# Two orders changed in the first batch of a two-layer attention kernel: value-row loads ahead of the last ternary piece, key copies between rotary swaps

## The chip, the cores and the metric

The kernel runs on one core of one Trainium2 chip. The metric is the device time of one execution in microseconds, the median of the runs; traces come from one further execution under the profiler.

## What is computed

Two layers, each a gated sum of an attention and a feed-forward branch, on x of shape (4, 512, 256) in float32:

```
xn = layernorm(x)
s = attention0(xn)   # 16 query heads, 4 key heads, width 128, rotary, value width 16,
                     # key j allowed for query i if i-64 < j <= i, or j < 32 and j <= i-64
g = silu(ffn0(xn))   # weights in bf16, ternary per group of 64: clip(round(w/mean|w|),-1,1)*mean|w|;
                     # silu(gate)*up, rms norm, projection
x = x + s*g
xn = layernorm(x)
s = attention1(xn)   # 16 heads of width 16, full, over (2, 256)-shaped blocks by the reshape
g = silu(ffn1(xn))   # float16 inputs, exact gelu
x = x + s*g
```

## The kernel before

One program, one stream of instructions for each engine, ordered by hand and tied by semaphores. A batch of 512 tokens is a pass of the loop `for b in range(B)`; each pass does layer 0 and then layer 1, and prepares the next batch's layer norm, transposes and first rotary tiles at its end. The first batch carries extra work: the ternary weights (six pieces of 128 x 1024, `TERN_ORDER`) are made on chip, one after another, between its attention steps.

**Layer 0's attention** runs in 16 units u (4 key heads g, 4 tiles of 128 queries t). A key head's group is five rotary tiles r = 5g to 5g+4, the keys first and then four query heads. For each tile PE makes the product (`rope_job`, line 923), DVE multiplies by the cosine out of PSUM (`times_cos`, 1408), ScalarE copies the two halves swapped (`swap`, 741 and 743), and the sine product and the sum follow: on DVE for the first five tiles of the first batch (1415, 1421), on Pool (GpSimd) otherwise (`rotate`, 599 and 603). The sum increments rope_done. The tiles of group g+1 are made during group g's units (`rope_at`: two at its first unit, two at its second, one at its third).

Tile t = 0 of a group reads keys from kT. Tiles 1 to 3 read kW, the keys laid out in 12 windows: four ScalarE copies of 128x384 by `key_windows` (lines 753 and 755), which increment kw_ready; PE's `scores0` waits for them at t = 1 and for rope_done 5(g+1) at t = 0. At step s PE's order is `scores0(s)`, rotary tiles, the feed-forward jobs, `turn_probs0(s-1)` (969), `attend0(s-2)` (983), then a ternary piece's transposes (`turn_weights`, 895 and 896) in some steps. `attend0` of unit 1 waits for vw_loaded. ScalarE copies turned probabilities out of PSUM (`first_blocks`, 766) and turned weights (707). DVE masks and takes the maximum (`mask_and_max`, 1427).

**The values.** V0 is stored to the DRAM tensor v_rows (line 500) and read back in windows to VW by four loads (507 three times, 509 once), 272 bytes a row, all in SP's queue. **The weights of rotary tiles** (wrope, five buffers) come through SP's queue too; the load of tile r waits until the cosine product of tile r-5 is done. **The ternary pieces** are loaded by `load_piece(n)` (524) in the same queue. The rooms are shared: piece 5 uses the room of piece 2 in wpT, so its load waits for tern_act 7, which is the first ScalarE operation (line 690) of `prepare(2)`. `prepare` converts, takes the magnitude and the sign (690, 692, 693); `prepare(1)` stands ahead of the first batch's steps, `prepare(2)` at the end of step 1, `prepare(5)` at the end of step 9 (`PREPARED`). DVE's `scales` and `quantise` (1312 to 1332) follow, two operations a step.

ScalarE's order at the start is: ternary piece 0, the transposed rows' copies, swaps 0 to 4 (`front(0)`), `prepare(1)`, a copy at 806, then at step 0 `key_windows(0, 0)`, swaps 5 and 6, and the exponentials of unit 0.

Of the kernel before, what the change touches and what calls it, by code (L numbers as in the profile page):

```python
# [10 lines left out]
ACT = mybir.ActivationFunctionType  # L11
AX = mybir.AxisListType

P = 128
B, SEQ, DIM = 4, 512, 256
TT = SEQ // P
# [5 lines left out]
WIN, FRONT = 64, 32  # L22
SCALE0 = 1.0 / float(np.sqrt(np.float32(DQK)))
QT = 32
NT = P // QT
SPAN = WIN + QT
NWIN = (TT - 1) * NT
# [122 lines left out]
def build(nc, A, out):  # L150
    ctx = ExitStack()
    with ctx:
# [78 lines left out]
        kW = cut(KW_AT, NWIN, P)  # L231
# [85 lines left out]
        s_full = sig("s_full", L0S + L1S)  # L317
# [147 lines left out]
        def _(sp):  # L465
# [87 lines left out]
            for b in range(B):  # L553
                for r in range(5, 5 * NKV):
                    load_wrope(b, r)
                    if r == 9:
                        store_values(b)
                    if r == 10:
                        load_windows(b)
                    if b and r == 11:  # L560
                        for t in range(TT):
                            store(b - 1, t)
                    if b == 0 and r == 9:
                        load_piece(5)
                if b == 0:
                    for n in range(N_F):
                        load_ffn1(n)
                if 0 < b < B - 1:
                    load_x(b + 1)
                for r in range(5) if b + 1 < B else ():  # L570
                    load_wrope(b + 1, r)
                for half in range(2):
                    spill(b, half)
                    deal(sp, b, 1 + half, range(2) if half else range(1))
                    deal(sp, b, 3 * half, range(2))
                if b == 0:
                    load_x(1)
                for g in range(1, NG):
                    if g >= 2:
                        sp.wait_ge(t_full.sem, t_full.at(b, L0T + 4 * GH * (g - 1)))  # L580
                    for part in range(2):
                        max_rows(sp, b, g, part)
# [89 lines left out]
        def _(act):  # L672
# [70 lines left out]
                nc.scalar.activation(sw[64:128, r % 2, :], src[0:64, :], ACT.Copy)\  # L743
                    .then_inc(swap_done.sem, 1)

            def key_windows(b, g):
                act.wait_ge(rope_done.sem, rope_done.at(b, 5 * g + 1))
                if g:
                    act.wait_ge(s_full.sem, s_full.at(b, TT * g))
                keys = kT[:, g % 2, :]  # L750
                for k in range(SPAN // QT):
                    src = keys[:, WIN + k * QT:WIN + k * QT + NWIN * QT].rearrange("p (n j) -> p n j", j=QT)
                    nc.scalar.activation(kW[:, :, k * QT:(k + 1) * QT], src, ACT.Copy).then_inc(kw_ready.sem, 1)
                front = keys[:, 0:FRONT].unsqueeze(1).broadcast_to([P, NWIN, FRONT])
                nc.scalar.activation(kW[:, :, SPAN:P], front, ACT.Copy).then_inc(kw_ready.sem, 1)  # L755

            def exps(b, u):
                for i in range(NT):
# [36 lines left out]
            def front(b):  # L795
                xnT_copies(b)
                for r in range(5):
                    swap(b, r)

            front(0)  # L800
            for b in range(B):

                if b == 0:
# [2 lines left out]
                    nc.scalar.activation(bo_bc[:, :], bo_bc[:, :], ACT.Copy, scale=0.5).then_inc(bo_halved, 1)  # L806
                for s in range(NKV * TT + 1):
                    if s < NKV * TT:
                        if s % TT == 0:
                            key_windows(b, s // TT)  # L810
                        for r in rope_at(s) if s == 0 else ():
                            swap(b, r)
                        exps(b, s)
                        for r in rope_at(s) if s else ():
                            swap(b, r)
                        for kind, i in ffn_at(b, s):
                            if kind == "gate":
                                half_tanh(b, i)
# [909 lines left out]
```

## Time and profile before

| what | value |
|---|---|
| median of 3 runs | 818.72 us (818.72 to 818.73) |
| the profiled execution | 823.13 us, of which the span 821.3 us |
| PE, DVE, ScalarE, Pool busy, share of the span | 94%, 74%, 58%, 36% |
| mean granted clock of PE | 0.985 of full (2.4 GHz) |
| chain that ended last, by engine | PE 68%, issue 11%, DVE 10%, ACT 4%, DMA 3% |

Times are microseconds from the span's start unless marked ns. ACT is ScalarE, SPq the queue that SyncE issues. A line of the timeline gives start, duration, engine, source line, operation, output and input, a count, and in brackets the idle time before it and what ended it. Rows that merge several instructions (x2, x8) give the time from the first start to the last end, so merged rows of one engine can overlap. Profiled and unprofiled times are compared each with its own kind.

### The profile page before, as it was taken

Reading aid. Unit: us, or ns where it says so; the run is one execution under the profiler, and the core shown is the slowest. Engines: PE = TensorE matmul, PEld = TensorE weight load, DVE = VectorE, ACT = ScalarE, POOL = GpSimd, SP = SyncE. Lnnn points to the kernel's source line nnn. Section 1 sums busy time; section 2 is a strip of 40 time slices with the busy share of each in tenths; the row PEclk is TensorE's granted clock in tenths of the full one; section 3 lists DMA queues with packets and bytes.
Section 4 is the critical chain, followed back from the end, with each engine's and each line's share of the span. In section 5 each row is a group of like instructions: output and inputs, shape, how many; then the busy total and the mean of one; then the engine's idle time right before and its main releaser. Section 6 shows DMA issues by size and latency. Waiting matters only on the chain.

```text
span 821.3 us, 13360 instructions
## 1 busy us (share of the span) xinstructions
PE 771.0 (94%) x4656; PEld 476.8 (58%) x4656; DVE 607.8 (74%) x1632; ACT 474.4 (58%) x968; POOL 299.4 (36%) x255
## 2 busy tenths in 40 slices
PE   4869879989999999999999999999999999999996
PEld 2546568736446667856436667865445666774543
DVE  6949877758857677888957678687967667677862
ACT  3769764443777664143796775133696776233483
POOL 1348861122008885002006886001103888100201
PEclk9979989999999999999999999999999999999999
DMA  9131002184003120057002210028101300017400
GB/s 296 62 85 52 1 27 84 52 233 103 3 11 102 35 63 1 1 159 201 3 2 63 75 59 14 1 102 235 26 2 37 88 27 1 1 48 216 98 3 26
DMA packets 56818, 55.37 MB, mean 67 GB/s; under 512 B 14256, under 2 KB 43312, under 8 KB 56752
## 3 DMA queue, kind: packets, MB, share of 16 engines
q1 hardware_dynamic: 52768, 49.63, 21.3%
q10 hardware_dynamic: 3664, 3.84, 1.7%
q0 software_dynamic: 320, 1.05, 0.4%
q8 instruction: 37, 0.61, 0.3%
q14 instruction: 29, 0.24, 0.1%
HBM read 39.00 MB, written 15.24 MB: 66 GB/s over the span
## 4 chain that ended last, share of the span: by engine, by line
PE 68%; issue 11%; DVE 10%; ACT 4%; DMA 3%; POOL 2%; SPq 1%; ACTq 0%; POOLq 0%; DVEq 0%
PE bank L923 14%; PE bank L1034 7%; PE bank L958 6%; PE bank L1241 5%; PE bank L1225 5%; PE bank L1020 5%; PE bank L1136 4%; PE bank L1164 4%; PE bank L1208 3%; PE bank L1001 3%; PE bank L969 3%; PE bank L1213 2%; PE bank L983 2%; DVE mx L1597 1%; ACT region L760 1%
## 5 line engine op out<-in xcount | busy, mean ns | idle before, releaser
L1597 DVE TENSOR_REDUCE mx<-bank 128x1 f32<-128x512 f32 x256 | 161.1, 683 | 29.0 <-PE bank L1164 24.3
L603 POOL TENSOR_TENSOR region<-region 128x512 f32<-128x512 f32 x75 | 99.8, 1330 | 148.0 <-DVE region L1415 143.3
L923 PE MATMUL bank<-xnT,wrope 128*128 128x512 f32 x320 | 147.2, 603 | 3.3 <-ACT xnT L730 1.2
L875 ACT ACTIVATE region<-bank 128x512 f32<-128x512 f32 x256 | 132.9, 602 | 25.5 <-PE bank L1213 24.0
L760 ACT ACTIVATE region<-region,nb 128x128 f32<-128x128 f32 x256 | 81.5, 390 | 54.6 <-DVE nb L1427 54.3
L599 POOL TENSOR_TENSOR region<-region,sin_sb 128x512 f32<-128x512 f32 x60 | 84.5, 1408 | 41.7 <-ACT region L743 41.1
L923 PEld LDWEIGHTS bank<-xnT,wrope 128*128 128x128 f32 x320 | 58.7, 194 | 65.6 <-issue 61.5
L632 POOL TENSOR_TENSOR region<-region,bo_bc 128x256 f32<-128x256 f32 x16 | 11.7, 729 | 205.4 <-DVE region L1476 205.4
L1408 DVE TENSOR_TENSOR region<-bank,cos_sb 128x512 f32<-128x512 f32 x80 | 54.3, 686 | 36.5 <-PE bank L923 36.1
L741 ACT ACTIVATE region<-bank 64x512 f32<-64x512 f32 x80 | 47.6, 595 | 52.1 <-DVE region L1408 41.4
L958 PE MATMUL bank<-region 128*128 128x128 f32 x512 | 74.2, 290 | 1.6 <-ACT region L755 1.6
L958 PEld LDWEIGHTS bank<-region 128*128 128x128 f32 x512 | 63.8, 196 | 13.6 <-issue 10.5
L1225 PE MATMUL bank<-region,V 128*17 128x512 f32 x512 | 67.4, 598 | 0.7 <-ACT region L875 0.7
L1208 PE MATMUL bank<-Qp,Kp 64*128 64x512 f32 x256 | 61.4, 430 | 0.4
L1034 PE MATMUL bank<-wpT,H 128*128 128x256 f32 x256 | 58.6, 382 | 0.0
L1453 DVE STREAM_TRANSPOSE o_turned<-bank 128x512 f32<-128x512 f32 x32 | 22.7, 711 | 44.7 <-PE bank L1225 42.5
L1433 DVE COPY region<-bank 128x512 f32<-128x512 f32 x48 | 33.0, 687 | 30.5 <-PE bank L969 30.5
L1034 PEld LDWEIGHTS bank<-wpT,H 128*128 128x128 f32 x256 | 47.7, 190 | 6.8 <-issue 0.8
L1164 PE MATMUL bank<-Kp,Qp 64*128 64x512 f32 x192 | 50.1, 476 | 1.5 <-DMA Kp<-scratch 1.2
L1136 PE MATMUL bank<-region,w0T 128*128 128x512 f16 x192 | 46.9, 388 | 2.7 <-ACT H L850 2.7
L1020 PE MATMUL bank<-xnT_hi,wguT 128*128 128x512 f32 x128 | 49.0, 464 | 0.3 <-DVE th L1438 0.3
L1427 DVE CUSTOM_DVE_ANT_0 region<-bank,mask_rest 128x128 f32<-128x128 f32 x192 | 44.0, 283 | 5.9 <-PE bank L958 5.7
(144 smaller groups left out, 1347.7 us busy)
## 6 DMA issues: line engine op xcount, KB each, us to landing
wrope<-in_wrope SPq DMA_DIRECT2D x80, 128.0 KB, 2.2
scratch<-region SPq DMA_DIRECT2D x16, 512.0 KB, 5.2
Qp<-scratch SPq DMA_DIRECT2D x56, 128.0 KB, 3.6
Kp<-scratch SPq DMA_DIRECT2D x56, 128.0 KB, 3.9
scratch<-region SPq DMA_DIRECT2D x16, 256.0 KB, 5.6
X<-in_x SPq DMA_DIRECT2D x4, 512.0 KB, 4.1
out<-X SPq DMA_DIRECT2D x16, 128.0 KB, 2.0
VW<-v_rows SPq DMA_DIRECT2D x16, 102.0 KB, 2.8
```

The source lines that it names most:

```text
L599: nc.gpsimd.tensor_tensor(sw[:, r % 2, :], sw[:, r % 2, :], sin_sb[:, :], ALU.mult)\
L603: nc.gpsimd.tensor_tensor(dst, dst, tiles(sw[:, r % 2, :], i), ALU.add)\
L760: nc.scalar.activation(Sm[:, u % 2, i, :], Sm[:, u % 2, i, :], ACT.Exp, bias=nb0[:, u % 2, i:i + 1], scale=-1.0)\
L875: nc.scalar.activation(P1[:, n % 8, :], turned_bank(n)[:, :], ACT.Exp, scale=SCALE1)\
L923: mm = nc.tensor.matmul(misc(b, name)[:, 0:width], lhs(c), xnT[:, c, :], start=(c == 0), stop=(c == DC - 1))
L958: mm = nc.tensor.matmul(s_bank[u % 2][:, i * P:(i + 1) * P], q, keys, start=True, stop=True)
L1020: mm = nc.tensor.matmul(misc(b, name)[:, :], wguT[:, c, col:col + P], part[:, c, :], start=(n == 0), stop=(n == 2 * DC - 1))
L1034: mm = nc.tensor.matmul(misc(b, ("proj", t))[:, 0:DIM], H[:, c, t * P:(t + 1) * P], wpT[:, c, :], start=(c == 0), stop=(c == HC - 1))
L1164: nc.tensor.matmul(scores_bank(m)[:, :], Qp[rows, 2 * g + hp, t * P:(t + 1) * P], Kp[rows, 2 * g + hp, :], start=True, stop=True)\
L1208: nc.tensor.matmul(turned_bank(n)[:, :], Kp[rows, 2 * g + hp, keys], Qp[rows, 2 * g + hp, :], start=True, stop=False)
L1225: mm = nc.tensor.matmul(o_bank[h * SLOT:h * SLOT + DVE1, :], V1[:, k, GH * g + h, :], P1[:, n % 8, :], start=(k == 0), stop=(k == TT - 1))
L1597: nc.vector.tensor_reduce(mx1[:, g % 2, column:column + 1], scores_bank(m)[:, :], AX.X, ALU.max)\
```

## The change

Two edits, both in the first batch. In SP's queue the load of ternary piece 5 moves from behind the load of rotary tile 9's weights to behind that of tile 14's, and so behind the four VW loads, which follow tile 10's. On ScalarE the four key copies of group 0 in batch 0 leave the head of step 0: one goes between swaps 2 and 3, one between swaps 3 and 4, and two follow swap 4, ahead of `prepare(1)`. For other groups and batches `key_window` is called four times in a row at the place of `key_windows`, with the same waits.

```diff
-                    if b == 0 and r == 9:
+                    if b == 0 and r == 14:
                         load_piece(5)
...
-            def key_windows(b, g):
-                act.wait_ge(rope_done.sem, rope_done.at(b, 5 * g + 1))
-                if g:
-                    act.wait_ge(s_full.sem, s_full.at(b, TT * g))
+            def key_window(b, g, k):
+                if k == 0:
+                    act.wait_ge(rope_done.sem, rope_done.at(b, 5 * g + 1))
+                    if g:
+                        act.wait_ge(s_full.sem, s_full.at(b, TT * g))
                 keys = kT[:, g % 2, :]
-                for k in range(SPAN // QT):
+                if k < SPAN // QT:
                     src = keys[:, WIN + k * QT:WIN + k * QT + NWIN * QT].rearrange("p (n j) -> p n j", j=QT)
-                    nc.scalar.activation(kW[:, :, k * QT:(k + 1) * QT], src, ACT.Copy).then_inc(kw_ready.sem, 1)
-                front = keys[:, 0:FRONT].unsqueeze(1).broadcast_to([P, NWIN, FRONT])
-                nc.scalar.activation(kW[:, :, SPAN:P], front, ACT.Copy).then_inc(kw_ready.sem, 1)
+                    dst = kW[:, :, k * QT:(k + 1) * QT]
+                else:
+                    src = keys[:, 0:FRONT].unsqueeze(1).broadcast_to([P, NWIN, FRONT])
+                    dst = kW[:, :, SPAN:P]
+                nc.scalar.activation(dst, src, ACT.Copy).then_inc(kw_ready.sem, 1)
...
-            front(0)
+            xnT_copies(0)
+            for r in range(5):
+                if r >= 3:
+                    key_window(0, 0, r - 3)
+                swap(0, r)
+            for k in range(2, TT):
+                key_window(0, 0, k)
             for b in range(B):
...
-                        if s % TT == 0:
-                            key_windows(b, s // TT)
+                        for k in range(TT) if s % TT == 0 and (b or s) else ():
+                            key_window(b, s // TT, k)
```

## Rows read from the trace of the kernel before

**Rows 1.** The page: busy us, share of the span and instructions of each engine.
```profile
PE 771.0 (94%) x4656; PEld 476.8 (58%) x4656; DVE 607.8 (74%) x1632; ACT 474.4 (58%) x968; POOL 299.4 (36%) x255
```
**Rows 2.** Waits of PE, 25 to 110 us: total us, times, longest.
```profile
PE bank L983 <- DMA VW<-v_rows: 5.1, 1, 5.1
```
**Rows 3.** Timeline of SP's queue: start, duration (us) of issues.
```profile
27.21 0.37 SPq L500 DMA_DIRECT2D v_rows<-V  x1
43.62 0.34 SPq L524 DMA_DIRECT2D wpT<-in_wp  x1
...
44.49 3.24 SPq L507 DMA_DIRECT2D VW<-v_rows  x3
47.77 0.47 SPq L509 DMA_DIRECT2D VW<-v_rows  x1
```
**Rows 4.** Waits of SP's queue, 0 to 60 us.
```profile
SPq L524 <- ACT w0T L690: 17.8, 2, 16.0
```
**Rows 5.** Timeline of ScalarE.
```profile
23.63 0.59 ACT L741 ACTIVATE region<-bank 64x512 f32<-64x512 f32 x1 [0.72 <-DVE region L1408]
...
26.79 1.06 ACT L690 ACTIVATE w0T<-th 128x1024 bf16<-128x1024 f32 x1
...
30.10 1.33 ACT L753 ACTIVATE region<-region 128x384 f32<-128x384 f32 x3
31.34 0.51 ACT L755 ACTIVATE region<-region 128x384 f32<-128x384 f32 x1
31.87 0.59 ACT L741 ACTIVATE region<-bank 64x512 f32<-64x512 f32 x1
...
48.06 0.60 ACT L766 ACTIVATE region<-bank 128x512 f32<-128x512 f32 x1
...
97.32 1.05 ACT L690 ACTIVATE w0T<-wpT 128x1024 bf16<-128x1024 f32 x1
```
**Rows 6.** Timeline of PE, steps 3 to 5.
```profile
46.85 0.66 PE L969 MATMUL bank<-ident,region 128*128 128x128 f32 x4 [1.83 <-ACT region L760]
...
52.58 0.63 PE L983 MATMUL bank<-region,VW 128*17 128x128 f32 x8 [5.08 <-DMA VW<-v_rows]
...
54.83 2.02 PE L958 MATMUL bank<-region 128*128 128x128 f32 x8
56.64 4.26 PE L923 MATMUL bank<-xnT,wrope 128*128 128x512 f32 x8
...
62.54 1.16 PE L958 MATMUL bank<-region 128*128 128x128 f32 x8
63.54 3.60 PE L923 MATMUL bank<-xnT,wrope 128*128 128x512 f32 x8
```
**Rows 7.** Timeline of DVE.
```profile
30.29 1.28 DVE L1408 TENSOR_TENSOR region<-bank,cos_sb 128x512 f32<-128x512 f32 x2
...
33.57 0.88 DVE L1314 TENSOR_SCALAR H<-H 128x16 bf16<-128x16 f32 x1
...
46.92 0.17 DVE L1314 TENSOR_SCALAR H<-H 128x16 bf16<-128x16 f32 x1
...
56.88 0.29 DVE L1427 CUSTOM_DVE_ANT_0 region<-bank,mask_first 128x128 f32<-128x128 f32 x1 [6.01 <-PE bank L958]
```
**Rows 8.** Windows: length, busy PE, PEld, DVE, ACT, POOL, granted clock, DMA share, GB/s.
```profile
47.50:48.50 1.00, 0.01 (x1) 0.00 (x0) 1.00 (x7) 0.98 (x2) 0.39 (x1) 0.61 0.95 200
...
57.50:58.50 1.00, 1.00 (x3) 0.52 (x2) 0.32 (x4) 1.00 (x4) 0.00 (x0) 0.77 0.00 0
...
70.00:80.00 10.00, 9.08 (x59) 6.51 (x57) 9.79 (x21) 8.54 (x15) 9.77 (x7) 1.00 0.15 43
```
**Rows 9.** Timeline of Pool (GpSimd).
```profile
33.16 1.26 POOL L599 TENSOR_TENSOR region<-region,sin_sb 128x512 f32<-128x512 f32 x1 [21.03 <-ACT region L743]
34.50 2.35 POOL L603 TENSOR_TENSOR region<-region 128x512 f32<-128x512 f32 x1
...
50.40 1.58 POOL L603 TENSOR_TENSOR region<-region 128x512 f32<-128x512 f32 x1
```

## The prediction

> **What bounds the kernel now.** The page comes first: PE is busy 94% of the span [rows 1], so a gain has to come out of one of PE's pauses, or out of what PE's order waits on. The waits of PE in the stretch that the change touches (the first batch, 25 to 110 us) come next: the longest is one of 5.1 us at line 983, the attention over the windowed values, for the load of VW [rows 2]. The SP queue's timeline says why VW is late. The value rows were stored at 27.21, but the next issue is that of the last ternary piece at 43.62, and the four window loads run behind it from 44.49 to 48.24 [rows 3]. The queue's own waits put 16.0 us of this on ScalarE's conversion of an earlier piece (line 690), whose room in wpT the last piece takes [rows 4]. So one queue holds a load that PE needs at unit 3 behind a load that nobody needs before 97.32 [rows 5].
>
> What is late next if VW is not is read from PE's own timeline [rows 6]: the turned probabilities of unit 2 at 46.85, the windowed attention at 52.58, sixteen weight transposes behind it, and the scores of unit 4 at 54.83. DVE stands 6.01 us idle for those scores [rows 7]; after them it has almost no pause (9.79 of the 10 us from 70 to 80) [rows 8], and what follows moves with them. **The scores of unit 4 are therefore the point at which I measure the gain.** They need three things: PE's order ahead of them, room in the banks, and the tenth rotary tile (rope_done 10).
>
> **The change part by part.**
>
> 1. Piece 5 goes from behind tile 9 to behind tile 14 in SP's queue. What it is moved past: the load of wrope 10, the four VW loads and wrope 11 to 14. Wrope 10 waits for the cosine product of tile 5, the first of two products of 0.64 us from 30.29 [rows 7], so it goes at about 31.0, and VW is issued from about 31.5 to 35.2 (it took 44.49 to 48.24) [rows 3]. The last load took from 47.77 to PE's start at 52.58, so 4.8 us [rows 3, 6]; VW is then there at about 40, and the wait of 5.1 us has no cause left. The piece itself waits, behind wrope 14, for the cosine product of tile 9 (unit 2's, between 41 and 44 us), so I expect its issue at some 43 to 44.5, about where it is now (43.62 [rows 3]); its reader starts at 97.32 [rows 5]. Cost: nothing, under a cover of some 45 us. Wrope 15 and later wait for products that come later still.
>
> 2. What is late behind the VW wait. The same attention (unit 1 of the windowed values, in PE's order at step 3) also needs ScalarE's copy at line 766, 48.06 + 0.60 = 48.66 [rows 5]. So not 5.1 but 52.58 - 48.66 = 3.9 us can go here. Then attention and transposes take 54.83 - 52.58 = 2.25 us at the half clock and end at 50.9. Then rope_done 10: Pool's last sum of the group runs 50.40 + 1.58 = 51.98 [rows 9]. It does not hang on VW: Pool waits there for ScalarE's swap. **Moving the load alone is so worth 54.83 - 51.98 = 2.85 us,** and the sum of tile 9 is what comes last in its place.
>
> 3. The key copies. Today ScalarE makes four of them in a row from 30.10, and the next swap starts at 31.87: 1.77 us [rows 5]. Two of them move ahead of swaps 3 and 4. There ScalarE pauses 0.72 us for the cosine product (23.63; the swap of tile 4 shows the same 0.72) and a copy lasts 0.51 with a spacing of 0.41 [rows 5]. So both fit, with 0.2 us left, and rope_done 1, which the first waits for, is the sum of tile 0, three tiles back in DVE's order. The other two, 0.41 and 0.53 us of spacing, stay ahead of the ternary preparation at 26.79 [rows 5] and push it by 0.94. Its reader on DVE is the reduction ahead of 33.57, which starts at 32.3, 2.4 us after the preparation is done now: covered. Net on ScalarE: 1.77 - 0.94 = 0.83 us earlier for the swap of tile 5; it cannot start before the cosine product is done, 30.97, and would start at 31.04. Does this reach tile 9? Pool's product of tile 5 starts at 33.16 behind that swap and ends at 34.42; DVE's scaling at 33.57 takes 0.88 us and ends just there, and the same scaling is 0.17 us long at 46.92, so DVE stood behind Pool [rows 7, 9]. With Pool 0.8 earlier DVE is let go at 33.6 to 33.7. DVE was ready at 33.57, so it gains 0.76 at most, and from there ScalarE, Pool and PE follow one another to the swap of tile 9. I take **0.75 us** off rope_done 10. The bounds are 0 (the two engines meet in another order) and 0.83; a loss of 0.5, half of the scaling and quantising work meeting a Pool sum of 1.1 us, is the end below nothing.
>
> The rule in the Trainium skill behind this row is that of the page "SBUF — State Buffer", section "Who interferes with whom": VectorE with two SBUF inputs or in a 2-port mode and GpSimd take a shared port in turns, and issue order decides who stands. The trace agrees at 33.57 (0.88 for 0.17 us), and by that rule a small shift can also turn the order round; that is the rival "other order" below, priced there from rows.
>
> 4. The clock. It reads 0.61 of full in 47.5 to 48.5, so it fell to the lower level (1.2 GHz) some 0.2 us into the VW wait, after pauses of 1.83 us before 46.85 and then this one [rows 6, 8]. It is back by 58.0 (0.77 in 57.5 to 58.5) [rows 8], after 5.4 us of unbroken work from 52.58. In the changed kernel PE pauses the same 1.8 us, then about 1.2 us for ScalarE's copy: the fall came so early in the VW wait that I expect it all the same. Work is then broken again by the wait for tile 9. So I take the scores of unit 4 and the tile behind them at the lower level, as now: gain 0. If it stays up instead, the scores cost 1.16 for 2.02 us and the two rotary tiles 3.60 for 4.26 [rows 6], that is 1.5 us more.
>
> The Trainium skill ("TensorE: Matmul & The Clock Gate", "Why this matters for your kernels") asks only that PE shall not stand idle for long between bursts. No single pause would be as long as the 5.1 us one, so read so the clock would stay up; that is the rival "clock kept", and [rows 8] speak against it.
>
> **Sum.** Scores of unit 4 at 51.98 - 0.75 = 51.23, and a few hundredths for the semaphore, in place of 54.83: 3.6 us. Everything behind follows DVE's chain, which leaves no pause in [rows 8], and no transfer there is timed otherwise than by that chain. The profiled execution has a span of 821.3 and took 823.13, so it becomes 817.7 and 819.6; the median of the runs is 818.72, 4.4 below the profiled one, and the same 3.6 us taken off give **815.1 us**.
>
> **Rivals.**
> - Clock kept. PE's gap splits in pauses short enough and full speed holds: 3.6 + 1.5 = 5.1, **813.6 us**. For it: no pause over 2.5 us is left. Against: the early fall [rows 8].
> - Other order of DVE and Pool at 33.6, so that the key copies bring nothing or cost half a microsecond: 2.85 to 2.35, **816.0 us**. For it: Pool's sum at 34.50 took 2.35 us against 1.58 at 50.40, it stood behind DVE by as little as 0.01 us [rows 9]. Against: the pair meets in the same relation when both come 0.75 earlier.
> - VW not early after all, or the gain given back: if the loads wait for something other than the piece (the store of the value rows, the cosine product), or if a later stretch of the first batch has a wait of its own in place, only the 0.75 or so is left: **817.9 us**, within 0.2%. Against: the store has 16 us, and DVE's share from 70 to 80 leaves no such wait [rows 8].
> - Slower: the clock. The place is the first batch after 60 us, where PE's pauses come at other times. A stretch at the lower level in which PE sets the pace costs about half its length; the one seen lasted from 47.7 to 58.0, 10.3 us [rows 8]. One more of that kind costs up to 5.1 us and ends at 815.1 + 5.1 = **820.2 us**. It decides from the point where a stretch of over 7.1 us is added. Against it: all later work moves together.
>
> **Chances.** Forecast 0.50; clock kept 0.17; other order 0.20; not early or given back 0.10; slower 0.03. The likeliest gives 815.1. Range: on the low side clock kept with one more pair of scores back at the upper level (5.1 + 0.9 = 6.0, 812.7, taken as 812.8); on the high side the other order's loss with some 0.7 us of clock (816.9). That leaves out the last two cases, 0.13, and the ends of the others. Faster by over 0.2% (1.6 us, about what a measurement of this kernel can tell from no change) 0.87; within 0.10; slower 0.03.
>
> **What would show it.** Right: VW issued from about 31.5 and no PE wait for it; the piece issued at 43 to 44.5; copies at line 753's place at 22.9 and 24.9 with the swaps at 23.63 and 25.56 unmoved; swap 5 at 31.0; the last Pool sum of group 1 ending at 51.2; scores of unit 4 at 51.3, at the lower clock. Wrong: the scores of unit 4 wait for something else (line 707's copies, a bank); swap 3 or 4 is late; DVE's work at 33.6 stands longer than 0.2 us; the gain at unit 4 is not found at the end of the first batch.

## The result, and the profile after

| | median us | runs | ratio to before (95%) |
|---|---|---|---|
| before | 820.43 (818.33 to 822.72) | 17 | |
| changed | 818.18 (814.99 to 820.93) | 17 | 0.9968 (0.9955 to 0.9981) |

The change makes the kernel 0.32% faster, 2.6 us (1.6 to 3.7) of 820.43. The forecast was 3.6 us, 815.1. The three runs of before that were known ahead, 818.72, lie 1.7 us under the median of the 17; on their scale the ratio gives 818.72 x 0.9968 = 816.1. The profiled execution took 818.63, its span is 816.8 at a mean clock of 0.990, against 821.3 at 0.985 before.

In all rows below, lines from 753 on stand 9 higher than in the kernel before wherever the key copies are split (L958 is L967, L983 is L992).

The page, busy time of the engines and the granted clock in 40 slices. The work is that of [rows 1] to within 0.5 us on PE, DVE and ScalarE and 1.6 us on Pool:

```profile
PE 771.3 (94%) x4656; PEld 476.6 (58%) x4656; DVE 608.3 (74%) x1632; ACT 474.3 (58%) x968; POOL 297.8 (36%) x255
...
PEclk9999989999999999999999999999999999999999
```

Waits of PE from 25 to 110 us (total, times, longest). The wait for VW of [rows 2] is gone; what stands there now is ScalarE's copy, 1.3 us, and a wait for Pool's sum ahead of the scores of unit 4:

```profile
PE bank L967 <- POOL region L603: 1.4, 1, 1.4
PE bank L992 <- ACT region L769: 1.3, 1, 1.3
```

The timeline of SP's queue, which answers to [rows 3]. VW is issued from 32.52 to 34.5, and the last ternary piece behind it at 45.95:

```profile
28.32 0.37 SPq L500 DMA_DIRECT2D v_rows<-V  x1
...
32.52 1.49 SPq L507 DMA_DIRECT2D VW<-v_rows  x3
34.05 0.47 SPq L509 DMA_DIRECT2D VW<-v_rows  x1
...
45.95 0.47 SPq L524 DMA_DIRECT2D wpT<-in_wp  x1
```

The three issues of line 507 take 1.49 us here and took 3.24 in [rows 3]. That difference is taken up below.

ScalarE, which answers to [rows 5]. Key copies are seen between the swaps, and the swap behind the last two is not held up by four in a row:

```profile
24.04 0.52 ACT L758 ACTIVATE region<-region 128x384 f32<-128x384 f32 x1
24.74 0.59 ACT L741 ACTIVATE region<-bank 64x512 f32<-64x512 f32 x1 [0.17 <-DVE region L1417]
...
27.89 0.94 ACT L758 ACTIVATE region<-region 128x384 f32<-128x384 f32 x2
...
32.14 0.59 ACT L741 ACTIVATE region<-bank 64x512 f32<-64x512 f32 x1
...
48.10 0.60 ACT L769 ACTIVATE region<-bank 128x512 f32<-128x512 f32 x1
```

PE, which answers to [rows 6]. The scores of unit 4 start at 51.68 and take 1.16 us, so they run at the upper clock level:

```profile
40.02 0.26 PE L904 MATMUL bank<-identb,w0T 128*128 128x128 bf16 x1 [2.98 <-ACT region L743]
...
48.85 0.41 PE L992 MATMUL bank<-region,VW 128*17 128x128 f32 x8 [1.28 <-ACT region L769]
...
51.68 1.16 PE L967 MATMUL bank<-region 128*128 128x128 f32 x8 [1.42 <-POOL region L603]
52.67 3.60 PE L932 MATMUL bank<-xnT,wrope 128*128 128x512 f32 x8
...
808.30 5.12 PE L1010 MATMUL bank<-wo_sb,region 128*128 128x256 f32 x16 [3.09 <-DVE region L1649]
```

DVE, then Pool, which answer to [rows 7, 9]. The pair met the other way round: in [rows 7] DVE's scaling stood (0.88 us) while its next operation took 1.23; here the scaling takes 0.17, and the quantising, which starts 0.11 us behind Pool's sum, takes 2.24; Pool's next product then stands in its turn (2.25):

```profile
34.67 0.17 DVE L1323 TENSOR_SCALAR H<-H 128x16 bf16<-128x16 f32 x1
34.88 2.24 DVE L1332 SCALAR_TENSOR_TENSOR w1T<-H,w1T 128x1024 bf16<-128x1024 bf16 x1
```

```profile
34.77 1.27 POOL L603 TENSOR_TENSOR region<-region 128x512 f32<-128x512 f32 x1
35.99 2.25 POOL L599 TENSOR_TENSOR region<-region,sin_sb 128x512 f32<-128x512 f32 x1
...
49.51 2.12 POOL L603 TENSOR_TENSOR region<-region 128x512 f32<-128x512 f32 x1
```

The windows (columns as in [rows 8]): first four stretches of before that hold all its lower clock, then those of after.

```profile
47.00:58.00 11.00, 5.92 (x38) 4.59 (x38) 4.73 (x19) 6.78 (x17) 3.79 (x2) 0.53 0.44 89
105.00:113.00 8.00, 6.72 (x35) 5.81 (x35) 5.65 (x14) 3.84 (x9) 5.71 (x4) 0.57 0.01 3
167.00:171.00 4.00, 3.20 (x10) 1.08 (x14) 0.88 (x2) 1.16 (x3) 1.81 (x1) 0.57 0.96 215
812.00:816.00 4.00, 3.27 (x8) 2.70 (x9) 1.10 (x3) 0.00 (x0) 0.60 (x1) 0.57 0.00 0
```

```profile
39.00:44.00 5.00, 3.98 (x19) 3.37 (x20) 4.25 (x11) 4.87 (x9) 4.56 (x4) 0.66 0.22 57
101.00:109.00 8.00, 6.88 (x37) 5.71 (x37) 5.54 (x15) 3.43 (x9) 5.04 (x4) 0.57 0.01 3
162.00:167.00 5.00, 3.81 (x15) 1.11 (x15) 1.25 (x3) 1.80 (x3) 2.20 (x2) 0.66 0.91 197
807.00:812.00 5.00, 3.70 (x11) 3.06 (x12) 1.94 (x4) 0.00 (x0) 0.72 (x1) 0.66 0.00 0
```

The granted clock is a mean of the two levels, 1.2 and 2.4 GHz (0.5 and 1 of full). A stretch of length T at a mean c so held 2 x (1 - c) x T at the lower one: before 2 x (0.47 x 11 + 0.43 x 16) = 24.1 us, after 2 x (0.34 x 15 + 0.43 x 8) = 17.1 us. Taken from windows of one microsecond it is 23.9 and 17.1; that is what "lower-level time" means below. The first 20 us are not in it: the column reads 1.00 there, although some weight loads take 0.34 us that take 0.19 at the upper level (rows in the last section). What the tables below give for e13 and e14, 0.6 and 0.2 us, stands after PE's last product.

From the first scores (unit 0) to those of unit 4 it was 54.83 - 29.23 = 25.60 us and is 51.68 - 30.33 = 21.35. So this pair of executions shows 4.25 us gained at unit 4, more than the 3.6 forecast, and the medians show 2.6. One pair can't tell why; that is what the runs are for. Unit 0 is a fair start for this distance, since the moved copies do not hold it back: it begins 7.52 us behind the swap of tile 2, the last before any of the copies, in both kernels (29.23 - 21.71 and 30.33 - 22.81).

### The profile page after: what moved, and what is told of

Its sections match the earlier page's. It is cut to its first block, busy times and chain, and to the rows that moved or that the text cites. A ratio compares the mean times of both kernels' runs of the same rounds, so it can differ in the third digit from the quotient of the medians.

```text
span 816.8 us, 13360 instructions
## 1 busy us (share of the span) xinstructions
PE 771.3 (94%) x4656; PEld 476.6 (58%) x4656; DVE 608.3 (74%) x1632; ACT 474.3 (58%) x968; POOL 297.8 (36%) x255
## 3 DMA queue, kind: packets, MB, share of 16 engines
q0 software_dynamic: 320, 1.05, 0.4%
## 4 chain that ended last, share of the span: by engine, by line
PE 68%; issue 11%; DVE 10%; ACT 4%; POOL 3%; DMA 2%; ACTq 0%; SPq 0%; POOLq 0%; DVEq 0%
PE bank L932 14%; PE bank L1043 7%; PE bank L967 6%; PE bank L1250 5%; PE bank L1234 5%; PE bank L1029 5%; PE bank L1145 4%; PE bank L1173 4%; PE bank L1217 3%; PE bank L1010 3%; PE bank L978 3%; PE bank L1222 2%; PE bank L992 2%; ACT region L763 1%; PE bank L1165 1%
## 5 line engine op out<-in xcount | busy, mean ns | idle before, releaser
L884 ACT ACTIVATE region<-bank 128x512 f32<-128x512 f32 x256 | 132.9, 603 | 25.6 <-PE bank L1222 24.1
L741 ACT ACTIVATE region<-bank 64x512 f32<-64x512 f32 x80 | 47.5, 594 | 50.3 <-DVE region L1417 40.9
L967 PE MATMUL bank<-region 128*128 128x128 f32 x512 | 73.9, 290 | 1.4 <-POOL region L603 1.4
L967 PEld LDWEIGHTS bank<-region 128*128 128x128 f32 x512 | 63.7, 196 | 13.4 <-issue 10.5
```

The source lines that it names most:

```text
L884: nc.scalar.activation(P1[:, n % 8, :], turned_bank(n)[:, :], ACT.Exp, scale=SCALE1)\
L967: mm = nc.tensor.matmul(s_bank[u % 2][:, i * P:(i + 1) * P], q, keys, start=True, stop=True)
```

## The experiments

Three theories. **A**: both parts work as forecast, the load 2.85 us and the key copies 0.75. **B**: the load brings little, because VW was late only beside a chain that would have made PE wait anyway; the key copies carry the gain. **C**: the clock carries it: where it falls and comes back is changed by the edits, or differs from one execution to the next.

### One part at a time

e1, the load alone on the kernel before; e2, the key copies alone; e3 and e4, the changed kernel and the kernel before once more, all beside each other.

```diff
-                    if b == 0 and r == 9:
+                    if b == 0 and r == 14:
                         load_piece(5)
```

The diff above is the whole of e1. e2 is the changed kernel with `r == 9` kept.

> The load of the last ternary piece behind tile 14's weights, the key copies as before. Theory (the move is worth what the prediction gave it, 2.85 us): 2.3 to 3.4 us faster than the kernel before over the rounds, PE's wait for VW gone, the scores of unit 4 behind Pool's last sum of the group. Rival (the move frees less than a microsecond, as another wait comes in its place): under 1.2 us. Second rival (the freed time also keeps the clock up): 3.5 us or more, and the scores of unit 4 take 1.16 us, not 2.02.

> The key copies between the swaps, the load of the last ternary piece as before. Theory: VW is issued behind the piece, the piece behind ScalarE, so all that ScalarE gains at the piece's release (0.75 us) is passed on: 0.5 to 1.0 us faster. Rival (other order of DVE and Pool at unit 0, the gain is lost there): within 0.3 us of no change, or up to 0.5 us slower, with DVE's quantising step behind mask 0 at 2.2 us and not 1.2.

> The changed kernel itself, beside its two halves. Theory (the parts add up): 3.0 to 4.2 us faster. Rival (the 17 runs' ratio is the truth and the profiled pair misleads by the rise of the clock at the start): 2.0 to 2.9 us. Its profile shows either the start's rise of the clock near 16.6 us as in the kernel before, with the scores of unit 4 near 51.2, or near 19.4 as in the profile seen, with 51.7.

> The kernel before against itself: 0 us, and the interval says what the others can tell apart. Its profile tells whether the first matmuls run at the lower clock until the same moment in each execution (16.6 us in the first profile) or not. Theory: the moment differs from execution to execution and the span by about 1 us or more with it. Rival: it is fixed for a kernel, and the scatter of 818.3 to 823.1 us has another source.

| kernel | median us (runs) | ratio (95%) | span, lower-level time | unit 0 to unit 4 |
|---|---|---|---|---|
| e1, load alone | 821.41 (12) | 1.0003 (0.9987 to 1.0020) | 819.6, 23.9 | 22.80 |
| e2, key copies alone | 816.53 (6) | 0.9950 (0.9932 to 0.9968) | 815.9, 17.5 | 21.84 |
| e3, changed | 819.28 (12) | 0.9983 (0.9964 to 1.0002) | 820.2, 23.9 | 21.35 |
| e4, before | 822.29 (12) | 1.0013 (0.9995 to 1.0031) | 820.4, 20.4 | 23.05 |

(Ratios are against 29 runs of before, median 821.23.)

The load alone, worth 2.85 us by the prediction, brings nothing that can be measured (between 1.1 us faster and 1.6 slower). Its mechanism is there all the same. e1's PE, from the attention to the scores of unit 4:

```profile
48.74 0.63 PE L983 MATMUL bank<-region,VW 128*17 128x128 f32 x8 [1.29 <-ACT region L766]
...
51.98 2.08 PE L958 MATMUL bank<-region 128*128 128x128 f32 x8 [0.79 <-POOL region L603]
53.85 5.58 PE L923 MATMUL bank<-xnT,wrope 128*128 128x512 f32 x8
```

No wait for VW, and unit 4 at 51.98, where the prediction put it: this execution starts as early as the first one of before (unit 0 at 29.18 for 29.23). But the kernel before, in its second profiled execution (e4), stood differently from the first. Its SP queue, its PE and its Pool:

```profile
45.76 1.49 SPq L507 DMA_DIRECT2D VW<-v_rows  x3
47.29 0.63 SPq L509 DMA_DIRECT2D VW<-v_rows  x1
```

```profile
51.31 0.63 PE L983 MATMUL bank<-region,VW 128*17 128x128 f32 x8 [2.54 <-DMA VW<-v_rows]
...
53.55 2.02 PE L958 MATMUL bank<-region 128*128 128x128 f32 x8
```

```profile
51.67 1.59 POOL L603 TENSOR_TENSOR region<-region 128x512 f32<-128x512 f32 x1
```

The three VW issues took 1.49 us, not 3.24, and PE waited 2.54 us for VW, not 5.08. Everything in this execution starts 1.27 us later than in the first (unit 0 at 30.50 for 29.23), yet VW is issued in full at 47.9 for 48.2. Pool's sum, the next in line, ends at 51.67 + 1.59 = 53.26, and unit 4 starts at 53.55. **So in this execution taking VW out of the way leaves 53.55 - 53.26 = 0.29 us**: the wait that PE shows runs beside a chain over ScalarE and Pool that is nearly as late. The 3.24 us of [rows 3] were an outlier; each of the other 19 traces, whatever the kernel, shows 1.49. Counted from unit 0, the three issues start at the same moment in both executions (15.26 us); the first execution is 2.54 us later at the attention, of which 1.75 come from the three issues and 0.79 from the last load, which took 4.81 us from its issue to PE's start (47.77 to 52.58) for 4.02 (47.29 to 51.31).

The key copies alone brought 4.1 us, more than five times their 0.75. Their order of DVE and Pool is that of the changed kernel. The measured sum of the two parts (e1 + e2: +0.2 - 4.1 = -3.9 us) is larger than that of both together (e3, -1.4; the changed kernel above, -2.6).

### The clock held

If the clock makes the difference, it has to be taken out. PE pauses several times between the scores of units 1 and 4 and in some later places of the first batch; spare products fill most of these pauses. They read a table and an identity and write over a bank whose real contents come after, so no step and no wait of another engine changes. In two places PE itself waits first until DVE has read that bank:

```diff
+            def fill(s, place):
+                dst = t_bank[1] if place == "rope" else s_bank[(s + 1) % 2]
...
+                for _ in range(FILLS.get((s, place), 0)):
+                    nc.tensor.matmul(dst[:, 0:P], ident[:, :], cos_sb[:, 0:P], start=True, stop=True)
```

It is called ahead of the scores, rotary tiles, turned probabilities, attention and weight turns of a step, in each of the four kernels (before, load alone, keys alone, both) with the counts that its pauses have room for (for both: 11 ahead of the turns of step 1, 4 and 5 ahead of the attention of step 3 and the scores of unit 4, and 2, 2, 2, 11, 7, 8 at steps 5, 5, 8, 10, 10, 13).

> The kernel before with spare matmuls (identity times a table, into a score bank that is free, result unused) in PE's pauses of the first batch: ahead of the second half of the first weight transposes, of tile 9, of the turned probabilities of unit 2, of the attention that waits for VW, and at steps 5, 8, 10 and 13. They are as long as the pauses, so the order of work stays. Theory (the clock's falls cost time that hides the schedule): the granted clock stays at its upper level from 36 to 130 us, and the time is 1.5 to 4 us under the kernel before. Rival (the falls cost nothing, other engines set the pace): within 0.8 us of it, or slower by the matmuls that overrun their pause. This is the base for the next three.

> The load move alone, the clock held up in the same way (pauses at this kernel's places). With the clock out of the way only the schedule is left. Theory A (the VW wait is 2.5 us in most executions, the 5.1 of the first profile an outlier, and Pool's sum stands 0.25 us behind it): 0 to 0.7 us faster than the filled kernel before. Theory B (the prediction's term): 2.3 to 3.3 us faster.

> The key copies alone, the clock held up. Theory A (they bring the 1.2 us seen between unit 0 and unit 4 in the profiles of the two kernels with the VW wait): 0.8 to 1.6 us faster than the filled kernel before. Theory B (as predicted, 0.75, passed on by the release of the piece): 0.4 to 1.0. The unfilled pair differed by 4 us or so: if that was the schedule, 3 us or more here.

> Both parts, the clock held up. Theory A (unit 0 to unit 4 is 1.7 us shorter in the profiles than in the ordinary execution of the kernel before): 1.3 to 2.3 us faster than the filled kernel before. Theory B (the prediction's sum, 3.6): 3.0 to 4.2. Against the changed kernel itself it should be 1 to 3 us faster if the falls of the clock are what it pays; it is then the fastest of all.

| kernel | median us (runs) | ratio (95%) | span, lower-level time | unit 0 to unit 4 |
|---|---|---|---|---|
| e5, before, filled | 816.95 (12) | 0.9957 (0.9941 to 0.9973) | 813.5, 7.4 | 22.81 |
| e6, load, filled | 818.46 (12) | 0.9971 (0.9956 to 0.9986) | 816.5, 10.9 | 22.84 |
| e7, keys, filled | 815.30 (6) | 0.9942 (0.9921 to 0.9963) | 813.7, 3.4 | 21.78 |
| e8, both, filled | 815.88 (7) | 0.9944 (0.9924 to 0.9965) | 814.2, 11.1 | 21.81 |

(Against 24 runs of before, 820.87.) The spare products alone make the kernel before 3.5 us faster by the ratio (3.9 between the medians). In the schedule from unit 0 to unit 4, where the granted clock reads 1.00 throughout in these four, the answer is already clean: the load is worth 0.0 us (22.81 and 22.84; 21.78 and 21.81), the key copies 1.03. The medians don't show it as cleanly, since the clock still falls in later places, and not in the same ones in each: e6, 1.5 us slower than e5, has 3.5 us more at the lower level in its profile, though over all runs their mean clocks agree (0.9939 and 0.9942).

The last two such places are one in the second stage of batch 0 (158 to 172 us) and the last output products of the kernel. 8 more spare products went ahead of the first, 11 ahead of the second:

```diff
+                    for _ in range(8) if b == 0 and t == 1 else ():
+                        nc.tensor.matmul(o_bank[:, 0:P], ident[:, :], cos_sb[:, 0:P], start=True, stop=True)
...
+                if b == B - 1:
+                    pe.wait_ge(mx1_done.sem, mx1_done.at(b, 4 * NH))
+                    for _ in range(11):
+                        nc.tensor.matmul(s_bank[0][:, 0:P], ident[:, :], cos_sb[:, 0:P], start=True, stop=True)
```

In these four kernels the 8 products write over the second half of layer 1's value rows of the first batch; the rest of the work and its order are as before, but that batch's result of layer 1 is another.

> The filled kernel before, with spare matmuls also in PE's 2.3 us pause behind the first product of layer 1's feed-forward branch (into the bank of the attention outputs, which is free there) and in its 3.1 us pause ahead of the last output products. Theory (falls of the clock are paid there too: the last 16 products took 5.1 to 5.4 us at the lower level): 2.5 to 4 us under the filled kernel before, 6 to 8 under the kernel before, and the granted clock at its upper level from 20 us to the end. Rival (the tail is set by DVE, Pool and the stores): under 1 us.

> The load move alone with all pauses filled. Theory (the move does nothing to the schedule, for Pool's sum ends where the scores of unit 4 start anyway): within 0.6 us of the kernel of the run before this one. Rival 1 (it costs something by itself, as e6 and e10 read): 1 to 2 us slower. Rival 2 (the prediction's term): 2 us faster or more.

> The key copies alone with all pauses filled. Theory (unit 0 to unit 4 is 1.0 us shorter, the rest of the 3.8 us is clock): 0.7 to 1.7 us faster than e13. Rival (the schedule gives it all): 3 us faster or more.

> Both parts with all pauses filled. Theory (the key copies' 1.0 us and nothing from the move): 0.7 to 1.7 us faster than e13, as e15. Rival (the prediction's sum): 3 us faster or more.

| kernel | median us (range, 6 runs) | ratio (95%) | span, lower-level time | unit 0 to 4, 0 to 15 |
|---|---|---|---|---|
| e13, before, held | 813.58 (812.36 to 815.42) | 0.9916 (0.9895 to 0.9937) | 811.6, 0.6 | 22.84, 90.17 |
| e14, load, held | 813.30 (812.73 to 814.14) | 0.9908 (0.9887 to 0.9930) | 812.3, 0.2 | 22.85, 90.17 |
| e15, keys, held | 812.67 (811.49 to 813.55) | 0.9901 (0.9881 to 0.9922) | 811.1, 0 | 21.79, 89.10 |
| e16, both, held | 812.98 (812.59 to 813.67) | 0.9906 (0.9887 to 0.9926) | 810.8, 0 | 21.79, 89.11 |

(Against 11 runs of before, 821.75.) The rows of PE at the scores of unit 4, one from each of the four:

```profile
53.12 1.16 PE L971 MATMUL bank<-region 128*128 128x128 f32 x8 [0.44 <-POOL region L603]
```

```profile
53.84 1.16 PE L971 MATMUL bank<-region 128*128 128x128 f32 x8 [0.46 <-POOL region L603]
```

```profile
52.42 1.16 PE L980 MATMUL bank<-region 128*128 128x128 f32 x8 [0.71 <-POOL region L603]
```

```profile
52.38 1.16 PE L980 MATMUL bank<-region 128*128 128x128 f32 x8 [0.67 <-POOL region L603]
```

In all four, the kernel before too, these scores wait for Pool's sum. In e13 PE does wait for VW just ahead of it, and it costs nothing:

```profile
51.27 0.41 PE L996 MATMUL bank<-region,VW 128*17 128x128 f32 x8 [0.90 <-DMA VW<-v_rows]
```

(That row is e13's again.) With the clock held, then, the load is worth 0.0 us at unit 4 and 0.00 at unit 15, the key copies 1.05 and 1.07, the whole change 1.05 and 1.06. Theory A falls by this, and B holds in the held schedule. The times agree: compared with e13 directly, the means are lower by 0.5 us for the load (standard error 0.5), 1.2 for the keys (0.5) and 0.8 for both (0.5). That excludes 2.85 us for the load, but could not show a microsecond by itself; the schedule shows it.

### Again, beside each other

To bound the parts better without the spare products, e9 (keys), e10 (load) and e12 (the changed kernel) ran again, with e11, in which PE's pauses ahead of unit 4 are made one: the attention of step 3 waits for the tile that the scores need, so that work behind it is unbroken.

```diff
+                    if b == 0 and s == 3:
+                        pe.wait_ge(rope_done.sem, rope_done.at(0, 10))
```

> The key copies alone, a second set of executions. Theory (the clock's moments scatter from execution to execution and six executions were too few): 1 to 3 us faster than the kernel before, nearer to the filled pair's 1.65 us than to the 4 of the first set. Rival (a property of this kernel): again 3.3 to 5 us faster.

> The load move alone, a second set. Theory (the move is worth nothing, since Pool's sum ends 0.3 us before the scores of unit 4 start in an ordinary execution): within 1.2 us of the kernel before. Rival (the prediction's term, 2.85 us): 2.2 us faster or more. The profile should again show VW's issue near 31 to 33 us and the scores of unit 4 behind Pool.

> The changed kernel with PE waiting for Pool's last sum of the group ahead of the attention over VW, so that its two pauses become one and what follows is unbroken. Theory A (after a fall the clock comes back sooner when the work behind the pause is unbroken, and this is what the VW wait gave for nothing): as fast as the key copies alone, 1 to 3 us under the changed kernel of this set, though the scores of unit 4 start 1.5 to 2.2 us later than in it. Theory B (only the schedule counts): 1.0 to 2.0 us slower than the changed kernel.

> The changed kernel, a third set, as the base for the run before. Theory (schedule gain 1.0 us by the filled runs, the rest is scatter of the clock): 0.5 to 3 us faster than the kernel before. Rival (the prediction): 3.6 us faster.

| kernel | median us (12 runs) | ratio (95%) | span, lower-level time | unit 0 to 4 |
|---|---|---|---|---|
| e9, key copies alone | 817.74 | 0.9960 (0.9941 to 0.9979) | 820.6, 23.9 | 22.75 |
| e10, load alone | 822.88 | 1.0023 (1.0007 to 1.0039) | 821.3, 24.2 | 22.81 |
| e11, one pause | 822.12 | 1.0004 (0.9981 to 1.0027) | 822.0, 28.0 | 23.59 |
| e12, changed | 818.94 | 0.9969 (0.9948 to 0.9991) | 818.2, 20.4 | 21.78 |

(Against 35 runs of before, 821.58.) The keys alone bring 3.8 us, the whole change 2.5, and the load alone costs 1.9 (0.6 to 3.2). Added to the keys it costs too: e2 to e3 2.7 us, e9 to e12 1.2, e7 to e8 0.6, e15 to e16 0.3. The first is more than the scatter of its runs (2.4 us between the means, standard error 0.8); each of the others is within it, but all four are of one sign. Alone it also costs between e5 and e6 (1.3 us between the means, standard error 0.4). With the clock held throughout no cost can be seen (0.5 us faster from e13 to e14, 0.4 slower from e15 to e16, each about its standard error). That points to the clock; by what it costs is not shown.

At unit 4 the load is not always worth nothing either. In e9, with the key copies moved and the load left where it was, Pool's sum ends at 50.15 + 2.12 = 52.27, and VW comes later:

```profile
50.15 2.12 POOL L603 TENSOR_TENSOR region<-region 128x512 f32<-128x512 f32 x1
...
51.48 0.63 PE L992 MATMUL bank<-region,VW 128*17 128x128 f32 x8 [3.27 <-DMA VW<-v_rows]
...
53.72 2.02 PE L967 MATMUL bank<-region 128*128 128x128 f32 x8
```

The three issues took 1.49 us here as well, but the last load took 4.77 us to PE's start (46.71 to 51.48). The scores start 1.45 us behind the sum; in e2, with 3.85 us for that load, 0.54 behind it. So where the copies have made the chain over Pool earlier, the early load does take something off the distance to unit 4 (22.75 and 21.84 without it, 21.35, 21.35 and 21.78 with it), and the times still do not show a gain. In the held kernels the work between the attention and the scores runs at the upper level and takes less (in e13 PE is done with it 1.41 us after the attention starts, where e4 took 2.24), which gives VW more room.

e11 gives no support to the thought that a whole piece of work brings the clock back sooner. PE stood 4.11 us in one piece instead of twice for shorter, then ran without a break from 51.85, and was still at the lower level at the scores:

```profile
51.85 0.63 PE L992 MATMUL bank<-region,VW 128*17 128x128 f32 x8 [4.11 <-POOL region L603]
...
54.10 2.02 PE L967 MATMUL bank<-region 128*128 128x128 f32 x8
```

By windows of one microsecond this stretch at the lower level lasts 6.8 us in e11 and 6.8 in e12, and e11's scores of unit 4 come 1.81 us later. Over the whole profile e11 has 7.6 us more at the lower level than e12; 3.4 of them stand between 39.7 and 43.1, ahead of the merged pause, and so are not its doing. Its median is 3.2 us above e12's (2.7 between the means, standard error 1.1).

### What beats both

The spare products can stay in a kernel for good, if they write to a free bank. For the place in the second stage that is a scores bank behind the third of its maxima:

```diff
+                    if b == 0 and t == 1:
+                        pe.wait_ge(mx1_done.sem, mx1_done.at(b, 3))
+                        for _ in range(8):
+                            nc.tensor.matmul(scores_bank(8)[:, 0:P], ident[:, :], cos_sb[:, 0:P],
+                                             start=True, stop=True)
```

e17 has all of them and the key copies, with the load left at tile 9; e18 has the whole change.

> The key copies alone with spare matmuls in all pauses, those in the 2.3 us pause of the feed-forward branch now in the bank that the next scores take, behind DVE's third maximum. Theory: as e15, 8 to 10 us under the kernel before and 5 to 7 under the changed one. Rival (the other bank's wait costs PE time): 1 us or more over e15.

> The changed kernel with the same spare matmuls. Theory (the load move is worth nothing with the clock held up): within 0.6 us of the run before this one. Rival (the prediction's term for the move): 2 us faster than it.

e17: 812.92 us (812.52 to 813.40, 4 runs), ratio 0.9881 (0.9860 to 0.9902). e18: 813.06 (812.64 to 814.57, 4 runs), 0.9887 (0.9868 to 0.9907). Before beside them: 822.38 (7 runs). Both are 1.1 to 1.2% faster than the kernel before, and no difference between them can be told. The tail of e17:

```profile
801.28 2.72 PE L1325 MATMUL bank<-cos_sb,ident 128*128 128x128 f32 x22
...
804.46 3.72 PE L1023 MATMUL bank<-wo_sb,region 128*128 128x256 f32 x16 [0.46 <-DVE region L1679]
```

(The profile counts each float32 product twice, so 11 stand as x22.) The last 16 products take 3.72 us; they took 5.12 in the changed kernel, after a pause of 3.09. And e17's windows at the stretches that held the lower level before:

```profile
48.00:60.00 12.00, 10.66 (x79) 7.33 (x78) 7.75 (x16) 9.89 (x24) 6.65 (x4) 1.00 0.38 78
100.00:112.00 12.00, 11.77 (x101) 9.85 (x100) 10.13 (x27) 9.84 (x22) 8.62 (x7) 1.00 0.01 3
158.00:172.00 14.00, 13.63 (x80) 5.98 (x72) 10.20 (x18) 6.46 (x8) 4.15 (x2) 1.00 0.83 211
```

## Why the prediction was wrong

The sign was right and the size was not. The sum was 2.85 + 0.75 + 0 = 3.6 us; what the parts turned out to be:

- **Part 1, the queue: right in what it does.** VW was issued from 32.52 for "about 31.5", with the whole execution 1.1 us later; the wait for it is gone. The piece went out at 45.95, not 43 to 44.5 (1.7 us of that is a wait for ScalarE, which the prediction didn't name), and nobody waited for it.
- **Part 2, what is late behind the VW wait: this is the step that failed.** The term "moving the load alone is so worth 54.83 - 51.98 = 2.85 us" was mis-sized. It measured 0.29 us in the second execution of before, 0.00 with the clock held, and 0.2 and 1.9 us of loss by the ratios of e1 and e10. The successor was named rightly, Pool's sum of tile 9, and it even came at 51.98 in e1. The mistake was its distance from VW, read in one execution: half of the VW wait there came from three DMA issues that took 3.24 us there and 1.49 in all the rest, and from a last load that took 4.81 us there, 4.02 in e4 and 3.85 in e2. The wait was 5.1 us once; in e4 it was 2.5, in e2 2.4 and in e9 3.3. In e4 all but 0.3 us of what its removal could save ran beside the chain over ScalarE and Pool. The price was a difference of two close events, of which one was an outlier, so the error was nearly as large as the term. Behind the moved keys up to 1.45 us of it is real at unit 4 (e9), but no run shows it as time.
- **Part 3, the key copies: right in what they do, a little low in size.** 0.75 forecast, 1.05 in the held schedule (22.84 to 21.79). The assumption that "the pair meets in the same relation" at 33.6 fell: in every profile with the moved copies Pool is first. That was the rival "other order", and its price (nothing gained, or half a microsecond lost) was wrong. DVE stands 1.0 us (2.24 for 1.23) where it stood 0.7 (0.88 for 0.17), and PE's pause ahead of the weight turns grows from 1.24 to 2.98, most of that because PE gets there earlier (its wait of 1.61 us for the key copies ahead of unit 1, which ended at 31.90 in before, is gone); but neither lies on the path to the tenth tile. On that path Pool's product of tile 5 starts 0.83 us nearer to unit 0 (33.43 - 30.33 = 3.10 for 34.43 - 30.50 = 3.93 in e4), just the net shift on ScalarE that the prediction worked out. Pool's sum behind it, 2.35 us in [rows 9], takes 1.27, but the next product takes 2.25 where it took 1.26 in e4, so the other order adds only 0.1 us to the gain there.
  The rule in the Trainium skill ("SBUF — State Buffer", "Who interferes with whom") that who issues first decides who stands was the right one to expect this by; the trace agrees, as 34.77 comes ahead of 34.88 on Pool and DVE and it is DVE that stands.
- **Part 4, the clock "falls all the same", gain 0: not settled by one execution.** In the profile of the changed kernel it did not fall there: the scores took 1.16 us, as in the rival "clock kept". In e1, e3, e10 and e12, which have the early load too, it did; the scores took 2.07 or 2.08 us in each. By the rule of the Trainium skill cited there ("TensorE: Matmul & The Clock Gate", "Why this matters for your kernels") the clock would have stayed up with all pauses short; at this place one of these five traces agrees, four do not. The fall moved too: in that one trace the clock is at the lower level from 39.7 to 43.2 us, from 2.7 us into the pause of 2.98 us ahead of the weight turns.
- **The sum against the median: wrong base.** Predicted was 818.72 - 3.6 from three runs within 0.01 us of each other; the kernel has executions from 818.3 to 822.7. The three stood 1.7 us low, so 1.7 of the 3.1 us between 815.1 and 818.18 is the base; the other 1.4 is the gain, 3.6 for the 2.25 between the two medians (2.6 by the ratio). That the gain came this near is luck: with 0.29 for the load and 1.05 for the keys the same sum gives 1.3 us. So is the nearness of 816.1, the result on the scale of the three runs, to the 816.0 of the rival "other order": that price has 2.85 us from the load and nothing or a loss from the keys, and the runs show the reverse.

**What the medians have beyond the schedule stays partly open.** The schedule gives 1.05 us for the key copies; unfilled they measured 4.1 and 3.8, and the whole change 2.6, 1.4 and 2.5. It is not that the clock is low for less time: over all executions the mean granted clock is 0.9866 to 0.9880 for before in the five comparisons, 0.9870, 0.9858 and 0.9863 for the changed kernel, 0.9873 and 0.9874 for the key copies alone. What differs is where it is low and what it costs there. From unit 0 to unit 15 four profiles with the old copy order took 96.88, 94.63, 94.94 and 94.13 us (mean 95.15), five with the new one 91.72, 94.29, 91.16, 93.49 and 93.35 (92.80): 2.35 us less, where held kernels show 1.07. Their lower-level time in that stretch is 14.9 us in the mean of the one, 14.0 of the other. What they take beyond the held kernels is so 4.98 / 14.9 = 0.33 us for each microsecond at the lower level in the old order, and 3.70 / 14.0 = 0.26 in the new. Read so, the lower level falls on less dear work once the copies are moved. But profiles of one copy order lie up to 3.1 us apart, and the 1.3 us in question (2.35 less 1.07) is well within that; that this is the rest of the medians' gain is possible, and not shown. For the clock as its source speaks that with spare products in its place, the gain of the keys shrinks from about 4 us to 1.65 between medians (e5, e7), and to 0.9 with the clock held throughout (e13, e15).

## What to carry to other kernels

A wait is not worth its length: take from it what runs beside it, and where the remainder is a difference of two events a few microseconds apart, read both in more than one execution before it is priced. When a kernel's engine of note pauses near the point where its clock falls, changes of a microsecond drown in where the clock falls; hold the clock with spare products, compare schedules between two fixed points, and then measure the real kernel with many runs beside each other. The spare products were worth 7 to 8 us here (e13, by the ratio and by the medians); the change itself was worth 1 us in the held schedule and 1.4 to 2.6 by the ratios of three sets without them.

## What the runs showed of the hardware that was not expected

The kernel before takes from 817.92 to 825.24 us in one and the same comparison (e4's twelve: 819.31 to 825.24, with a mean clock between 0.985 and 0.989). A higher mean clock need not even be the faster execution: of the changed kernel's 17, six at 0.990 took 818.18 to 818.95 us, while of seven at 0.985 six took 817.06 to 817.30 and one 820.93. With the clock held (e13) it takes 812.36 to 815.42. The first batch from unit 0 to unit 15 differs by 2.75 us among four profiles of the old order, and in two held kernels of that order by nothing (90.17).

The clock also rises at different times. The last weight load of the first rotary tiles at the lower level and the first at the upper stand, in before, at

```profile
16.42 0.34 PEld L923 LDWEIGHTS bank<-xnT,wrope 128*128 128x128 f32 x1 [0.52 <-issue]
...
17.14 0.19 PEld L923 LDWEIGHTS bank<-xnT,wrope 128*128 128x128 f32 x1 [0.39 <-issue]
```

and in the changed kernel at

```profile
18.94 0.34 PEld L932 LDWEIGHTS bank<-xnT,wrope 128*128 128x128 f32 x1 [0.52 <-issue]
...
19.54 0.19 PEld L932 LDWEIGHTS bank<-xnT,wrope 128*128 128x128 f32 x1 [0.26 <-issue]
```

The edits come later than both, and e1 (16.46) and e12 (16.89) side with the one, e4 (18.98), e2 (19.11), e3 (18.57) and e9 (19.43) with the other. Unit 0 shifts with it: it starts at 29.2 in before and e1 and at 29.7 in e12, and at 30.3 to 31.0 in the changed kernel, e2, e3, e4 and e9. The Trainium skill ("TensorE: Matmul & The Clock Gate", "What's actually happening") says that the number of first matmuls at the lower level differs from run to run of one kernel; the traces agree: 16.42 us in the first execution of before and 18.98 in the second, 2.6 us apart.

The clock fell with no long pause. In before it read 0.61 from 47.5 [rows 8], 0.2 us into the VW wait, after a pause of 1.83; in the changed kernel it fell at 39.7 us, inside a pause of 2.98, and 5.12 us of output products at its end follow a single pause of 3.09. Small fills hold it: 2 to 11 products of 0.25 us (2.72 us for 11) in a pause, 70 in e17 and 71 in e18.
